# A graph network kernel on one NeuronCore: the node stages behind layers 0, 3 and 4 take their normalisation with nodes on partitions

## The diff under test

In stages 0, 3 and 4 the matmuls of mean, variance and spread go, with the squares on ScalarE and the centring and scaling on VectorE. Instead TensorE turns a chunk into PSUM (`turn`, 8 transposes), VectorE takes moments there (`row_moments`), ScalarE writes the normalised chunk with nodes on partitions (`normed`), TensorE turns it back (`turn_normed`, 8 transposes), and ScalarE and VectorE copy a half each into `xT` (in stage 3 VectorE also scales both halves). Roots of the preceding chunk stand before the turning back, its table products behind it; in stage 4, without roots, the table products stand before it. The queue is one chunk deep. In stage 4 the relu writes in place. In stage 6 the turned chunks go round three PSUM areas instead of two. Left out below: the declarations of semaphores and of the matrix that falls away.

```diff
--- before.py
+++ after.py
@@ -250,6 +249,7 @@
         part = [rows[:, i * FC * CW:(i + 1) * FC * CW].rearrange("p (f n) -> p f n", f=FC) for i in range(4)]
         u, t = [part[0], part[1]], [part[2], part[3]]
         st = part[3]
+        y_node = [x.rearrange("p f n -> p (f n)").rearrange("p (k d) -> p k d", k=4) for x in t]
         small = rows[:, 4 * FC * CW:4 * FC * CW + CW]
         stats = small[:, 0:48].rearrange("p (b k s) -> p b k s", b=2, k=4)
         moments = small[:, 64:80].rearrange("p (b k s) -> p b k s", b=2, k=4)
@@ -290,7 +290,8 @@
         edge_den_ps = [ps[0:9, 2 + b, D:D + P] for b in range(2)]
 
         den_ps = [ps[:, 6 + b, 0:9 * len(x)].rearrange("p (k h) -> p k h", h=9) for b, x in enumerate(DEN_PARTS)]
-        turned_ps = [ps[:, 4 + 2 * b:6 + 2 * b, :].rearrange("p c (k d) -> p (c k) d", d=D) for b in range(2)]
+        turned_ps = [ps[:, 2 + 2 * b:4 + 2 * b, :].rearrange("p c (k d) -> p (c k) d", d=D) for b in range(3)]
+        of_node_ps = turned_ps[0]
         gat_node_ps = [ps[:, 6 + b, 0:D + 4] for b in range(2)]
         edge_node_ps = [ps[:, 6 + b, 0:TW] for b in range(2)]
 
@@ -892,6 +895,8 @@
                 if s not in DEN_STAGES or i >= NCH:
                     return
                 lo, n = CHUNKS[i]
+                if i > 1 and s in (0, 3):
+                    copies_made(i - 2)
                 if i > 0 and s == 0:
                     pe.wait_ge(v_ready, lb + i)
                 elif i > 0 and s == 3:
@@ -920,44 +925,44 @@
                     ins = mm(ps[0:H, INV_BANKS[i], k * P:(k + 1) * P], inv[:, ROW_OF[i] + k, 0:H], ident[:, :], start=True, stop=True)
                 ins.then_inc(inv_turned, 1)
 
-            def mean(i):
+            def turn(i):
+
+                pe.wait_ge(v_ready, lb + i + 1)
+                if i > 0:
+                    pe.wait_ge(normed_ready, NCH * LN_STAGES.index(s) + i)
+                for k in range(CHUNKS[i][1] // P):
+                    for f in range(FC):
+                        ins = nc.tensor.transpose(of_node_ps[:, k, f * P:(f + 1) * P], u[i % 2][:, f, k * P:(k + 1) * P], ident[:, :])
+                ins.then_inc(u_turned, 1)
+
+            def copies_made(i):
+
+                pe.wait_ge(st_ready, NCH * s + i + 1)
+                pe.wait_ge(copied_back, lb + i + 1)
+
+            def turn_normed(i):
+
+                pe.wait_ge(normed_ready, lb + i + 1)
+                if i > 0:
+                    copies_made(i - 1)
+                if s == 0 and i + 1 < NCH:
+                    pe.wait_ge(v_ready, lb + i + 2)
+                elif s == 3 and i + 1 < NCH:
+                    pe.wait_ge(from_act, NCH * FROM_ACT_STAGES.index(s) + i + 2)
+                for f in range(FC):
+                    for k in range(CHUNKS[i][1] // P):
+                        ins = nc.tensor.transpose(ps[:, f, k * P:(k + 1) * P], y_node[i % 2][:, k, f * P:(f + 1) * P], ident[:, :])
+                ins.then_inc(turned_back, 1)
+
+            def turned(i):
 
                 n = CHUNKS[i][1]
                 pe.wait_ge(v_ready, lb + i + 1)
-                for f in range(FC):
-                    ins = mm(ps[:, 3, 0:n], mean_w[:, :], u[i % 2][:, f, 0:n], start=f == 0, stop=f == 1)
-                ins.then_inc(mean_ready, 1)
-
-            def variance(i):
-
-                n = CHUNKS[i][1]
-                pe.wait_ge(sq_ready, lb + i + 1)
-                if i > 0:
-                    pe.wait_ge(st_ready, NCH * s + i)
+                if i >= 3:
+                    pe.wait_ge(row_out, rb + ROW_OF[i - 2])
                 for k in range(n // P):
                     for f in range(FC):
-                        ins = mm(ps[:, 2, k:k + 1], t[i % 2][:, f, k * P:(k + 1) * P], mean_w[:, 0:1],
-                                 start=f == 0, stop=f == 1)
-                ins.then_inc(var_ready, 1)
-
-            def spread_rstd(i):
-
-                n = CHUNKS[i][1]
-                pe.wait_ge(diag_ready, lb + i + 1)
-                for k in range(n // P):
-                    ins = mm(ps[:, 2, k * P:(k + 1) * P], std[:, i % 2, 4 + k:5 + k].broadcast_to([P, P]), ident[:, :],
-                             start=True, stop=True)
-                ins.then_inc(rstd_ready, 1)
-
-            def turned(i):
-
-                n = CHUNKS[i][1]
-                pe.wait_ge(v_ready, lb + i + 1)
-                if i >= 2:
-                    pe.wait_ge(row_out, rb + ROW_OF[i - 1])
-                for k in range(n // P):
-                    for f in range(FC):
-                        ins = nc.tensor.transpose(turned_ps[i % 2][:, k, f * P:(f + 1) * P], u[i % 2][:, f, k * P:(k + 1) * P], ident[:, :])
+                        ins = nc.tensor.transpose(turned_ps[i % 3][:, k, f * P:(f + 1) * P], u[i % 2][:, f, k * P:(k + 1) * P], ident[:, :])
                 ins.then_inc(row_ready, n // P)
 
             def roots(i):
@@ -1009,19 +1014,20 @@
                     if x >= 1:
                         turned(x - 1)
             elif s in LN_STAGES:
-                for x in range(NCH + 2):
-                    if 0 <= x - 1 < NCH:
-                        variance(x - 1)
+                for x in range(NCH + 1):
+                    if x < NCH:
+                        turn(x)
                     factors(x + 1)
+                    if x >= 1:
+                        copies_made(x - 1)
+                        if root:
+                            roots(x - 1)
+                        else:
+                            table_rows(x - 1)
                     if x < NCH:
-                        mean(x)
-                    if 0 <= x - 1 < NCH:
-                        spread_rstd(x - 1)
-                    if x >= 2:
-                        pe.wait_ge(st_ready, NCH * s + x - 1)
-                        if root:
-                            roots(x - 2)
-                        table_rows(x - 2)
+                        turn_normed(x)
+                    if x >= 1 and root:
+                        table_rows(x - 1)
             else:
                 for i in range(NCH):
                     factors(i + 1)
@@ -1210,17 +1216,25 @@
             if s in FROM_ACT_STAGES:
                 fb = NCH * FROM_ACT_STAGES.index(s)
 
-            def squares(i):
-
-                n = CHUNKS[i][1]
-                act.wait_ge(c_ready, lb + i + 1)
-                nc.scalar.activation(t[i % 2][:, :, 0:n], u[i % 2][:, :, 0:n], ACT.Square).then_inc(sq_ready, 1)
-
-            def stds(i):
+            def normed(i):
 
                 nk = CHUNKS[i][1] // P
-                act.wait_ge(var_ready, lb + i + 1)
-                nc.scalar.activation(std[:, i % 2, 0:nk], ps[:, 2, 0:nk], ACT.Sqrt, bias=eps[:, :]).then_inc(std_ready, 1)
+                act.wait_ge(diag_ready, lb + i + 1)
+                for k in range(nk):
+                    ins = nc.scalar.activation(y_node[i % 2][:, k, :], of_node_ps[:, k, :], ACT.Identity,
+                                               scale=std[:, i % 2, 4 + k:5 + k], bias=shift[:, i % 2, k:k + 1])
+                ins.then_inc(normed_ready, 1)
+
+            def copy_back(i):
+
+                lo, n = CHUNKS[i]
+                act.wait_ge(turned_back, lb + i + 1)
+                ins = nc.scalar.activation(xT[:, 0, lo:lo + n], ps[:, 0, 0:n], ACT.Copy)
+                if s == 3:
+                    ins.then_inc(half_copied, 1)
+                    act.wait_ge(half_held, i + 1)
+                    ins = nc.scalar.activation(xT[:, 1, lo:lo + n], ps[:, 1, 0:n], ACT.Copy)
+                ins.then_inc(copied_back, 1)
 
             def deviations(i):
 
@@ -1235,7 +1249,7 @@
                 act.wait_ge(diag_ready, lb + i + 1)
                 tables_stored(act, cb + i - 2)
                 for k in range(nk):
-                    ins = nc.scalar.activation(tb(w, (cb + i) % 2)[:, k, :], turned_ps[i % 2][:, k, :], ACT.Identity,
+                    ins = nc.scalar.activation(tb(w, (cb + i) % 2)[:, k, :], turned_ps[i % 3][:, k, :], ACT.Identity,
                                                scale=std[:, i % 2, 4 + k:5 + k], bias=shift[:, i % 2, k:k + 1])
                 ins.then_inc(row_out, nk)
 
@@ -1251,7 +1265,7 @@
                     act.wait_ge(to_act, NCH * TO_ACT_STAGES.index(s) + i + 1)
                 if s == 4:
                     for f in range(FC):
-                        ins = nc.scalar.activation(t[i % 2][:, f, 0:n], u[i % 2][:, f, 0:n], ACT.Relu, bias=bias[:, 4, f:f + 1])
+                        ins = nc.scalar.activation(u[i % 2][:, f, 0:n], u[i % 2][:, f, 0:n], ACT.Relu, bias=bias[:, 4, f:f + 1])
                 if s in (5, 6):
                     nc.scalar.activation(t[i % 2][:, :, 0:n], u[i % 2][:, :, 0:n], ACT.Relu, scale=-1.0).then_inc(below_ready, 1)
                     act.wait_ge(below_ready, NCH * (s - 5) + i + 1)
@@ -1299,17 +1313,22 @@
                     if x >= 2:
                         normed_out(x - 2)
             elif s in LN_STAGES:
-                for x in range(NCH + 2):
```

(92 more changed lines are left out.)

## The program it belongs to

```python
def _layernorm(x, axis=-1, eps=1e-05):
    m = jnp.mean(x, axis=axis, keepdims=True)
    v = jnp.var(x, axis=axis, keepdims=True)
    return (x - m) / jnp.sqrt(v + eps)
...
    edge_index = jnp.stack([src, dst])            # 53125 edges, 3125 nodes, 256 features
    x = _layernorm(x + _L0_gnn_ref(x, ...))       # layer 0: attention with edge features
    x = _layernorm(x + _L1_gnn_ref(x, ...))       # layers 1, 2, 3: mean of neighbours @ Wl.T + b + x @ Wr.T
    x = _layernorm(x + _L2_gnn_ref(x, ...))       # layer 4: relu(sum of norm * (x @ W.T)[src] + b)
    x = _layernorm(x + _L3_gnn_ref(x, ...))       # layers 5, 6: graph attention
    return x
```

## The kernel as it stood

| quantity | value |
|---|---|
| measured, median of 3 | 3496.54 us |
| profiled execution, its own time / its span | 3497.62 / 3495.8 us |
| busy share PE / DVE / ACT / POOL | 81% / 52% / 35% / 46% |
| granted TensorE clock over the span | 0.888 |
| node stage behind layer 0 | about 985 to 1103 us |
| node stage behind layer 3 | about 1854 to 1945 us |
| node stage behind layer 4 | about 2163 to 2236 us |
| node stage behind layer 6 | about 3409 us to the end |
| one chunk of 512 nodes in steady state, stages 0 / 3 / 4 / 6 | 16.6 / 12.2 / 8.3 / 11.7 us |

### Its profile

The page is one execution under the profiler, slowest core; times in us unless marked ns, Lnnn a source line. Parts: engine busy times, 40 slices in busy tenths (PEclk is TensorE's granted clock), DMA queues, the critical chain, the costliest instruction groups (busy, mean ns, idle before and its releaser), DMA issues.

```text
span 3495.8 us, 52481 instructions
## 1 busy us (share of the span) xinstructions
PE 2841.2 (81%) x13583; PEld 1785.8 (51%) x13584; DVE 1817.5 (52%) x4660; ACT 1236.4 (35%) x3156; POOL 1619.5 (46%) x1469
## 2 busy tenths in 40 slices
PE   6887888888889999999999998657666766666674
PEld 4444555555555555556557555445544544544452
DVE  6996988899941000000003001366666636666665
ACT  3664555555521001001002000454444445444444
POOL 5994656666513004004002200377777537777750
PEclk8997999999979999999999999788888777788885
DMA  6327777777701321321330332245555424555431
GB/s 213 114 100 186 213 198 206 199 210 201 193 20 60 100 86 56 103 85 56 99 91 4 98 100 63 85 133 141 137 140 141 112 80 135 137 140 141 138 104 38
DMA packets 238757, 424.50 MB, mean 121 GB/s; under 512 B 53795, under 2 KB 155095, under 8 KB 238335
## 3 DMA queue, kind: packets, MB, share of 16 engines
q1 hardware_dynamic: 163519, 234.32, 22.3%
q0 software_dynamic: 60544, 173.03, 18.8%
q10 hardware_dynamic: 14400, 13.93, 1.4%
HBM read 381.52 MB, written 39.62 MB: 120 GB/s over the span
## 4 chain that ended last, share of the span: by engine, by line
PE 48%; POOL 17%; DVE 14%; issue 11%; ACT 3%; DMA 3%; DVEq 1%; SPq 1%; ACTq 0%; POOLq 0%
PE ps L742 24%; POOL rows L2138 17%; PE ps L626 5%; PE ps L605 4%; PE ps L992 3%; DVE norm L1517 3%; PE ps L972 3%; DVE norm L1340 2%; DMA rows<-table,src_idx 2%; PE ps L928 1%; DVE spread L1507 1%; ACT norm L1165 1%; PE ps L910 1%; PE ps L592 1%; DVE al L1346 1%
## 5 line engine op out<-in xcount | busy, mean ns | idle before, releaser
L2138 POOL DMA_INDIRECT rows<-table,src_idx x1248 | 1404.1, 1125 | 536.8 <-issue 375.3
L742 PE MATMUL ps<-rows,rT 128*128 128x448 f16 (+1 forms) x3200 | 816.7, 342 | 16.6 <-DMA rows<-adjacency 16.6
L742 PE MATMUL ps<-rows,spread 128*128 128x448 f16 (+1 forms) x1600 | 546.8, 342 | 0.0
L742 PEld LDWEIGHTS ps<-rows,rT 128*128 128x128 bf16 x3200 | 312.0, 98 | 278.0 <-issue 25.2
L2092 POOL CAST rT<-rows 128x1024 bf16<-128x1024 f32 (+1 forms) x28 | 26.9, 960 | 829.0 <-ACT rows L1282 829.0
L1533 DVE TENSOR_TENSOR rows<-ps,norm 128x896 f32<-128x896 f32 (+1 forms) x24 | 24.6, 1026 | 672.9 <-PE ps L742 672.9
L799 PE MATMUL ps<-rows,spread 128*128 128x260 f32 x832 | 272.4, 494 | 65.0 <-DVE rows L1648 64.9
L605 PE MATMUL ps<-rT,spread 128*128 128x272 f32 x832 | 252.8, 429 | 69.0 <-DVE norm L1340 67.7
L799 PE MATMUL ps<-rows,w_roots 128*128 128x260 f32 x832 | 261.6, 476 | 42.8 <-DVE rows L1648 42.7
L1648 DVE TENSOR_TENSOR rows<-rows,ps 128x1024 f32<-128x1024 f32 x208 | 249.0, 1197 | 29.3 <-issue 23.7
L799 PEld LDWEIGHTS ps<-rows,spread 128*128 128x128 f32 x832 | 202.6, 252 | 118.6 <-DVE rows L1648 70.0
(11 more groups left out here) (270 smaller groups left out, 4310.8 us busy)
## 6 DMA issues: line engine op xcount, KB each, us to landing
rows<-adjacency SPq DMA_DIRECT2D x140, 560.0 KB, 3.7
rT<-table SPq DMA_DIRECT2D x316, 136.0 KB, 2.9
spread<-in_tiles SPq DMA_DIRECT2D x104, 256.0 KB, 4.1
rows<-table,src_idx POOLq DMA_INDIRECT x1248
rT<-table ACTq DMA_DIRECT2D x100, 136.0 KB, 3.8
w_table<-in_tiles SPq DMA_DIRECT2D x52, 256.0 KB
adjacency<-rT SPq DMA_DIRECT2D x4, 2800.0 KB, 10.9
adjacency<-acc SPq DMA_DIRECT2D x3, 2800.0 KB, 11.9
```

Source lines behind the costliest of these rows:

```text
L742: ins = mm(chunk_ps[c % 2][:, f, 0:width], xp[k][:, t, f * P:(f + 1) * P], ring[c][q][:, i, :], start=t == 0 and k == 0, stop=t == ROWS - ...
L2138: pool.indirect_dma_start(src_rows(l, par)[:, k, :], None, tables[l][:, :], bass.IndirectOffsetOnAxis(ap=src_idx[:, g * T + k:g * T + k + ...
```

## Forecast, written ahead of the run

TensorE was taken to bound stages 0 and 3, rings across engines stages 4 and 6. Terms -15, -10, -4 and -12 us sum to -41 us, 3455.5 us; allowing for unseen waits, forecast 3458 us, range 3438 to 3482 us.

## Timing with the edit

The edit saved 1.0% of the run time.

The changed kernel takes 3460.9 us (median of 4 runs, 3454.84 to 3470.48) beside 3496.8 us for the kernel before: a ratio of 0.9898, 95% interval 0.987 to 0.9926. Timed again later on, beside other kernels, the ratio was 0.9922 (0.99 to 0.9943).

The account below looks back on a forecast made before the run.

Parts of the forecast that it names:

- The terms of stages 0 and 3: Node stages behind layers 0 and 3: shorter steady chunks plus shallower start and end, -15 us and -10 us.
- that of stage 4: Node stage 4: steady chunk 8.3 us becomes about 9 us, but slow first chunks and end get shorter, -4 us.
- that of the last stage: Stage 6: third PSUM area removes the 3.20 us the turning waited for ScalarE, over four or five chunks, -12 us.
- new ring: Per chunk: turn, moments (1.41 us and small steps), next inputs, ScalarE's 1.91 us, turning back; partly eats the gain.
- VectorE's own 7 us: Stage 6: VectorE's work of 7 us a chunk was to be the next limit once the turning's wait went.
- Less work for TensorE: Variance, mean and spread go, 4.3 us a chunk at full clock; sixteen added transposes take about 2 us, 3.9 at half.
- Roots cover most of the new ring, with a stall of 1 to 2 us a chunk: Stages 0 and 3: TensorE's roots work was to hide most of the added waiting, leaving 1 to 2 us a chunk.
- The steady chunks of stages 0 and 3: Some 2 us less for each of five steady chunks in stage 0; 1 us a chunk less in stage 3.
- Start and end: Stages 0 and 3: the pipeline's shallower start and end was to save 5 us in each stage.
- The way to the other side: TensorE idles, clock halves through roots and table products; three stages lose 36 us, about 3520 us; chance of slower 0.04.

Follow-up runs that it names:

- both orders changed: The changed kernel with table products ahead of the turning back and VectorE's shift ahead of the next inputs, in stages 0 and 3: 3428.12 us, ratio 0.9778.

## Review

### Why the prediction was right, and where its sum was not

The forecast was 3458 us, with 3438 to 3482 us as its range; the kernel took 3460.9 us beside 3496.8 us. Direction and size came out, but the terms did not: the four stages gave 30 us by the profiles where the terms add up to 41. The terms of stages 0 and 3 were 9 and 7 us too large, that of stage 4 was 5 us too small, and that of the last stage was met. That the median lies only 3 us from the forecast is in part luck, since 36 us by the medians is more than the 30 us of the stages.

The main cause of the gain is that the last stage and stage 4 got shorter, by 12.1 us (10.5 us in a second profile) and 9.4 us; stages 0 and 3 gave only 6 and 3 us. In these two the work taken off TensorE came back as waiting: TensorE idles 3.9 us in a chunk of stage 0 and 2.9 us in one of stage 3, in a new ring through VectorE and ScalarE that GpSimd lengthens.

- **The last stage: right.** The forecast said that a third area removes the wait of the turning for ScalarE, 12 us. A chunk went from 11.7 to 8.4 us and the stage from 88.7 to 76.6 us. With this line put alone into the kernel before, the stage took 78.2 us, the other stages kept their times, and the kernel ran at a ratio of 0.9957 (0.9939 to 0.9975). What limits the chunk next is not VectorE's own 7 us, as forecast, but a ring of VectorE's inputs with almost 6 us of TensorE's factors and turning at the lower clock level.
- **Less work for TensorE: right, and in stages 0 and 3 worth little by itself.** Sixteen transposes take 1.8 to 2.0 us at the higher clock level (0.87 to 1.09 us for eight) where variance, mean and spread took 4.3. In a steady chunk of stage 0 TensorE's busy time fell from 16.6 to 12.6 us, and its idle time rose from nothing to 3.9. In stage 3 it fell from 12.2 to 11.4 us in one chunk and rose to 12.7 in the next, where the clock was 0.78, and 2.9 us of waiting came on top.
- **"Roots cover most of the new ring, with a stall of 1 to 2 us a chunk": the step that failed.** TensorE waited 3.9 us in a chunk of stage 0 and 2.9 us in stage 3 (time idle ahead of the turning back). The forecast had the inputs of the next chunk in its ring, but did not ask what GpSimd does at that moment. VectorE's inputs of the next chunk stand ahead of the shift that ScalarE waits for, and both are held up by GpSimd's splitting of the table: in stage 3 the inputs take 2.43 us in place of 1.11, in stage 0 two input instructions take 2.19 in place of 1.42 and the shift 1.88 in place of 0.17. With the splitting cut to one cast the wait was 1.4 and 1.0 us, what the forecast said, and the chunks took 12.3 and 10.7 us, shorter than before by 4.3 and 1.5; the kernel took 3441.67 us where the changed one took 3475.82 in the same rounds. With the shift put ahead of the inputs the changed kernel's ratio to the kernel before went from 0.9898 to 0.9838 (3443.8 us).
- **The steady chunks of stages 0 and 3, forecast 2 us and 1 us shorter: the terms that were mis-sized.** In stage 0 a chunk took 16.5 us, as before (one of 14.8 in a second profile); in stage 3 it took 14.2 and 15.6 us, where 12.2 us had been: longer by 2 to 3 us. Part of this is the clock. The chunk's table products stand right behind TensorE's wait, and took up to 5.55 us in place of 3.45, that is, partly at the lower of the two levels (1.2 in place of 2.4 GHz). With the wait filled by a second making of the roots they took 3.46 us throughout.
- **How the loss divides, in stage 0:** a chunk took 16.5 us in the changed kernel; 14.8 us with the wait filled, where the clock stayed up and VectorE was held up as before; 12.3 us without the splitting, where neither happened. So 1.7 us are the clock and 2.5 us VectorE's waits. In stage 3 it stays open, because with the wait filled TensorE's own work (13.0 us) set the chunk.
- **Start and end, forecast 5 us a stage: about right.** From the last chunk's mean to the end of its table products it was 28.5 us in stages 0 and 3 (1074.1 to 1102.6, 1916.1 to 1944.6); from the last chunk's turning it is 17.6 us (1080.8 to 1098.4, 1920.8 to 1938.4), 10.9 us less. But 6.9 of these are the roots and table products of one chunk, which the deeper queue left behind the last mean and the shallower one makes ahead of the last turning: work moved, not saved. Up to that point the two stages are 5 and 8 us longer than before, with these 6.9 us in it. Without them the end gives 4 us in each, and the rest gives 2 us in stage 0 and costs 1.4 us in stage 3.
- **Stage 4: forecast -4, measured -9.4 us.** Its steady chunk takes 8.2 to 9.0 us where the forecast said 9, beside 8.3 us before: even. Its end, from the last mean or turning on, shrank from 18.6 to 11.7 us, where the table products of one chunk more now fall into TensorE's earlier waits, and its start up to there from 55.1 to 52.6 us. GpSimd has little to do in this stage (6.12 us of 63): VectorE's inputs keep their 1.12 us.
- **The way to the other side**, a falling clock that costs 2 us a chunk through roots and table products, was a real mechanism. It reached the turning back and the table products and not the roots (1.6 to 3.0 us a chunk in stage 3, 1.7 us in stage 0). Before the change stage 0 had lost more than that to the clock, 3.5 us a chunk in factors, mean and spread, and what the changed kernel saves there pays for what it loses behind its wait.

What the ring withheld is shown by taking it off the path. With the table products put ahead of the turning back, and the shift ahead of the inputs, TensorE is busy without a gap in stage 0 at a granted clock of 1.00, a chunk takes 10.7 us, and the kernel takes 3428.12 us, a ratio of 0.9778 (0.9754 to 0.9803). Without GpSimd's splitting that order is no faster (0.9807, 0.979 to 0.9825): what GpSimd does then is off the path. Not settled: why the clock fell in stage 0 of the kernel before, where TensorE never waited. The variance alone does not do it (1.00 in stage 3), nor do the same factors without it (1.00 with both orders changed); no run separates them further.

### What to carry to other kernels

When work is taken off the engine that bounds a stage, write down the new ring with every engine's order in it, and price each instruction with what the neighbours do at that moment, not with its length alone: here a four-element instruction cost 1.9 us. Put the step that another engine waits for ahead of the step that only prepares the next chunk, and put the bounding engine's longest independent work into its wait; each of the two alone gave 20 us or more. Read a stage's steady part and its end apart, and when the depth of a queue changes, count which chunk's work stands on which side of the cut before the difference is called a gain.

### What the runs showed that was not expected

- VectorE and GpSimd hinder each other only in some pairs: with an input in PSUM VectorE's 1024-column product kept its 1.22 us beside GpSimd's subtraction; two instructions of 512 columns with both inputs in SBUF went from 1.42 to 2.19 us, and one of four columns from 0.16 to 1.87 us.
- Transposes did not lower the clock: in the kernel with both orders a chunk of 10.7 us holds sixteen of them (1.75 us) and the granted clock was 1.00. The Trainium skill, "TensorE: Matmul & The Clock Gate", section "Part 4: PE-mode transpose", says that the full clock does not engage for transposes. Among the matmuls of this chunk the trace does not agree: eight took 0.87 us, where eight at the lower level took 1.94. No run here shows what a stretch of transposes alone would get.
- TensorE's clock fell without a wait of TensorE: before the change a steady chunk of stage 0 was 16.6 us of unbroken TensorE work at a granted clock of 0.79. With both orders changed a chunk is unbroken too, at 1.00. At full clock the work that went and the transposes that came would make 2.5 us of difference; the chunk is 5.9 us shorter, and the rest is the clock.
- The edge stage of layer 0, the same code in all ten profiles, ended between 977.1 and 992.8 us, and in the two profiles of the changed kernel at 985.7 and 992.8. Such a spread can be why the profiled execution shows 27 us of difference and the medians 36 and 23 us; no run shows what causes it.
